# A two-pass graph layer: a smaller first block, another order at the start, and late slots in a ring half

## The chip, the cores and the metric

The kernel runs on one core of a Trainium2 chip. TensorE (PE in the rows) multiplies, and loads its weights on a queue of its own (PEld); VectorE is DVE, ScalarE is ACT, GpSimd is POOL, SyncE is SP. DMA queues move data between the chip's memory and the on-chip buffer. The metric is the device time of one execution in microseconds (us); lower is better.

## The reference

With 5120 nodes of 64 features, a dense 5120 x 5120 matrix `adj` in float32 (105 MB) and the identity `res = x`, the layer is

```python
u = par_u[0] * par_u[1] * (diag_u[:, None] * x[:nu] @ W_u) + x[:nu]
i = par_i[0] * par_i[1] * (diag_i[:, None] * x[nu:] @ W_i) + x[nu:]
e = jnp.concatenate([u, i], axis=0)
h = adj @ (adj.T @ e)
mu = jnp.mean(h, axis=-1, keepdims=True)
var = jnp.var(h, axis=-1, keepdims=True)
out = (h - mu) * jax.lax.rsqrt(var + 1e-05) * ln_gamma + ln_beta + x
result = _layernorm(x + out)
```

`adj` is used twice, as `adj.T @ e` and as `adj @ (...)`, and each of its bytes is read once from the chip's memory.

## The kernel before

The columns of `adj` are cut into ten blocks of 512 (`NB`, `W`). A block is loaded in ten loads of 1 MB, each with four panels of 128 rows (`NS` loads, `SUP` panels), into one of two halves of the buffer `ring`; so a half is loaded again every second block, once its panels have been transposed (L224). The SP queue issues all loads in order, after the two loads of `x` (L216, L217).

For each block b, PE first computes y = adj_b.T @ e: `multiply(b, s)` (L572) takes one load, two products of 256 columns for each of its panels, in the two column halves of the array. When the tenth load is done, DVE turns y out of the accumulators (`turn_y`, L445), and ACT writes it in 16 copies (`copy_y`, L316) to `y_rep`, in the form in which PE needs it as weights. Then PE computes adj_b @ y: `product(b, k)` (L606) needs adj_b transposed in blocks of 32 x 32, which DVE makes (`turn`, L437) into slots, 16 of them to a block (`SLOTS`): eight (`SA`) for the first 20 panels and eight for the others, called the block's two chunks here. Slots lie in the buffer `turned`, which holds four of them (`R`); a slot is written again when its product is done (L434). Only the slots of the last block lie in the half of `ring` that is loaded no more (L187 to L190). After a chunk, ACT copies its sums out (`move_sums`, L323, L329), and POOL adds them to `h_sums` (L251); both work by four groups, and a copy waits for the add two before it.

The order on PE is written out by hand: the two chunks of a block stand apart, with five loads of `multiply` behind each (L645 to L661). The engines are programmed apart, each with its own list, and meet at semaphores.

At the start, `e` is made in five batches of eight panels. PE transposes `x` (`turn_x`, L549), ACT copies that out (L302), PE multiplies with the weights (`embed`, L558), and DVE scales (L409), adds `x` (L413), reduces each row to its sum (L417) and takes the mean away (L419; the norm would take it away later). The four DVE instructions of a batch run one after another. Nine small DMAs of constants are issued by ACT (L282 to L292), one of them a broadcast of a row of 132 numbers to 128 partitions.

At the end come two layer norms, in four parts (`NORM`) over ACT, PE, DVE and POOL. `turn_h` (L634) and `sum_squares` (L642) of the first two parts stand between products of the last block, and DVE's `invert` of these parts (L471) stands ahead of the last two `turn`.

## Time and profile before

| | us |
|---|---|
| median of 3 runs | 417.71 |
| the runs | 416.29, 417.71, 419.99 |
| the profiled execution, its own time | 416.65 |
| its span | 414.4 |

The span is what the profiler sees, from the first to the last instruction; 2.25 us of the profiled execution's time lie around it. All times within the trace are counted from the span's start. The rows further down are of this one execution.

### The profile page before, as it was taken

Reading aid. Unit: us, or ns where it says so; the run is one execution under the profiler, and the core shown is the slowest. Engines: PE = TensorE matmul, PEld = TensorE weight load, DVE = VectorE, ACT = ScalarE, POOL = GpSimd, SP = SyncE. Lnnn points to the kernel's source line nnn. Section 1 sums busy time; section 2 is a strip of 40 time slices with the busy share of each in tenths; the row PEclk is TensorE's granted clock in tenths of the full one; section 3 lists DMA queues with packets and bytes.
Section 4 is the critical chain, followed back from the end, with each engine's and each line's share of the span. In section 5 each row is a group of like instructions: output and inputs, shape, how many; then the busy total and the mean of one; then the engine's idle time right before and its main releaser. Section 6 shows DMA issues by size and latency. Waiting matters only on the chain.

```text
span 414.4 us, 14699 instructions
## 1 busy us (share of the span) xinstructions
PE 381.1 (92%) x6864; PEld 246.9 (60%) x6864; DVE 262.0 (63%) x235; ACT 110.5 (27%) x279; POOL 81.0 (20%) x92
## 2 busy tenths in 40 slices
PE   0779999999999999999999999899999999999980
PEld 0646656666666676566566666666665665664660
DVE  1495290839466593947659395655939476489656
ACT  1200510701420170143016015201701430161362
POOL 0136000003030312304030330403133040302334
PEclk9989999999999999999999999999999999999995
DMA  8999999496976979697795969768796967000003
GB/s 242 384 387 386 387 385 385 164 392 236 362 266 249 321 251 391 234 332 253 259 359 203 392 219 355 278 236 301 261 391 238 339 250 261 2 3 3 2 3 127
DMA packets 56305, 108.68 MB, mean 262 GB/s; under 512 B 2218, under 2 KB 5034, under 8 KB 56244
## 3 DMA queue, kind: packets, MB, share of 16 engines
q1 hardware_dynamic: 55456, 107.49, 71.9%
q8 instruction: 54, 0.88, 0.9%
q10 hardware_dynamic: 788, 0.25, 0.4%
q14 instruction: 7, 0.06, 0.0%
HBM read 106.42 MB, written 1.31 MB: 260 GB/s over the span
## 4 chain that ended last, share of the span: by engine, by line
PE 83%; DVE 8%; issue 4%; ACT 2%; DMA 2%; POOL 1%; SPq 0%; DVEq 0%; POOLq 0%
PE psum L572 42%; PE psum L606 38%; DVE ring L437 3%; DMA x_all<-in_x_dram 2%; DVE turned L437 1%; ACT turned L360 1%; ACT y_rep L316 1%; POOL x_all L267 1%; PE psum L558 1%; DVE e_all L413 1%; PE psum L634 1%; DVE x_all L519 1%; PE psum L642 1%; DVE stat L417 1%; DVE e_all L419 1%
## 5 line engine op out<-in xcount | busy, mean ns | idle before, releaser
L437 DVE STREAM_TRANSPOSE turned<-ring 128x1280 f32<-128x1280 f32 x144 | 203.1, 1475 | 66.4 <-PE psum L606 66.2
L572 PE MATMUL psum<-ring,e_all 128*64 128x256 f32 x1600 | 178.3, 383 | 0.0
L606 PE MATMUL psum<-turned,y_rep 32*64 32x320 f32 x4608 | 164.8, 430 | 4.8 <-issue 4.4
L572 PEld LDWEIGHTS psum<-ring,e_all 128*64 128x64 f32 x1600 | 114.1, 138 | 64.5 <-issue 9.6
L606 PEld LDWEIGHTS psum<-turned,y_rep 32*64 32x64 f32 x4608 | 104.2, 132 | 62.3 <-issue 15.1
L251 POOL TENSOR_TENSOR h_sums<-h_new,h_sums 128x320 f32<-128x320 f32 x68 | 56.9, 867 | 286.4 <-ACT h_new L329 286.4
L316 ACT COPY y_rep<-y_own 32x256 f32<-32x256 f32 x160 | 64.4, 402 | 92.4 <-DVE y_own L445 90.5
L329 ACT COPY h_new<-psum 128x320 f32<-128x320 f32 x68 | 27.3, 427 | 169.0 <-PE psum L606 151.2
L445 DVE STREAM_TRANSPOSE y_own<-psum 128x256 f32<-128x256 f32 x10 | 4.5, 449 | 59.6 <-PE psum L572 59.6
L437 DVE STREAM_TRANSPOSE ring<-ring 128x1280 f32<-128x1280 f32 x16 | 22.5, 1474 | 0.1
L606 PE MATMUL psum<-ring,y_rep 32*64 32x320 f32 x512 | 20.8, 438 | 0.6
L606 PEld LDWEIGHTS psum<-ring,y_rep 32*64 32x64 f32 x512 | 10.0, 131 | 10.4 <-DVE ring L437 6.1
L558 PE MATMUL psum<-turned 128*128 128x128 f32 x40 | 6.5, 314 | 4.6 <-DVE e_all L419 4.6
L239 POOL TENSOR_TENSOR x_all<-x_all 128x512 f32<-128x512 f32 x5 | 5.2, 1038 | 26.5 <-DVE e_all L419 26.5
L549 PE MATMUL psum<-const_sb,x_all 128*128 128x128 f32 x20 | 4.2, 360 | 5.4 <-issue 5.4
L558 PEld LDWEIGHTS psum<-turned 128*128 128x128 f32 x40 | 5.8, 222 | 5.4 <-ACT turned L302 3.2
L409 DVE TENSOR_TENSOR turned<-psum,row_scale 128x512 f32<-128x512 f32 x5 | 3.4, 684 | 6.1 <-PE psum L558 6.1
L634 PE MATMUL psum<-gc,h_sums 128*128 128x128 f32 x40 | 5.2, 282 | 1.8 <-DVE h_sums L495 1.8
L549 PEld LDWEIGHTS psum<-const_sb,x_all 128*128 128x128 f32 x20 | 3.4, 191 | 5.4 <-issue 5.4
L634 PEld LDWEIGHTS psum<-gc,h_sums 128*128 128x128 f32 x40 | 4.7, 192 | 2.9 <-DVE h_sums L495 2.4
L242 POOL TENSOR_TENSOR x_all<-x_all,vec_sb 128x512 f32<-128x512 f32 x5 | 6.2, 1280 | 0.0
L267 POOL TENSOR_TENSOR x_all<-turned,x_all 128x512 f32<-128x512 f32 (+1 forms) x3 | 4.4, 1450 | 9.5 <-ACT turned L360 9.4
(41 smaller groups left out, 69.2 us busy)
## 6 DMA issues: line engine op xcount, KB each, us to landing
ring<-in_adj_dram SPq DMA_DIRECT2D x100, 1024.0 KB, 11.7
x_all<-in_x_dram SPq DMA_DIRECT2D x1, 768.0 KB, 7.4
out_dram<-x_all SPq DMA_DIRECT2D x2, 384.0 KB, 2.9
x_all<-in_x_dram SPq DMA_DIRECT2D x1, 512.0 KB, 4.6
out_dram<-x_all SPq DMA_DIRECT2D x2, 256.0 KB, 2.2
const_sb<-in_constants_dram ACTq DMA_DIRECT2D x1, 96.0 KB, 3.6
vec_sb<-in_vectors_dram ACTq DMA_DIRECT2D x1, 66.0 KB, 6.9
turned<-in_weights_dram ACTq DMA_DIRECT2D x4, 16.0 KB, 6.7
```

The source lines that it names most:

```text
L239: nc.gpsimd.tensor_tensor(x_batch(k), x_batch(k), x_batch(k), ALU.add).then_inc(x_doubled, 1)
L242: nc.gpsimd.tensor_tensor(by_panel(x_batch(k)), by_panel(x_batch(k)), on_panels(beta_sb, BATCH), ALU.add).then_inc(x2_ready, 1)
L251: nc.gpsimd.tensor_tensor(to, h_new[n % 2][:, :].rearrange("p (t i) -> p t i", i=Q), to, ALU.add).then_inc(h_added, 1)
L267: nc.gpsimd.tensor_tensor(rows_of(x_all, k), rows_of(gz_all, k), rows_of(x_all, k), ALU.add).then_inc(z_ready[k], 1)
L316: last = nc.scalar.copy(to[Q * g:Q * (g + 1), c, dh], of)
L329: nc.scalar.copy(h_new[n % 2][:, :].rearrange("p (t i) -> p t i", i=Q), sums_in(b, chunk, g)).then_inc(h_moved, 1)
L437: nc.vector.transpose(slot(n).rearrange("p (m t i) -> p t m i", i=Q, m=GA), of.rearrange("p t (m j) -> p t m j", j=Q)).then_inc(t_ready, 1)
L549: tr = pe.transpose(xt_ps[k % 2][:, j * P:(j + 1) * P], x_batch(k)[:, j * P:(j + 1) * P], ident)
L558: mm = pe.matmul(xw_ps[k % 2][:, j * P:(j + 1) * P], xt_sb[k % 2][:, j * P:(j + 1) * P], w2[:, g * P:(g + 1) * P], start=True, stop=True)
L572: mm = pe.matmul(y_ps(b)[D * c:D * (c + 1), 0:W // 2], e_all[:, t * D:(t + 1) * D], panels(b % 2)[:, t, W // 2 * c:W // 2 * (c + 1)], star ...
L606: mm = pe.matmul(h_ps(b, k // SA)[g][D * h:D * (h + 1), 0:PW], y_rep[b % 2][rows, m * D:(m + 1) * D], by_half[rows, i, h], start=(m == 0), ...
L634: mm = pe.matmul(g_ps(k)[:, i * P:(i + 1) * P], h_sums[:, at:at + P], gc2[:, :], start=True, stop=True)
```

## The change

There are eleven blocks instead of ten: two of 256 columns, which lie side by side in the first half of `ring`, and then nine of 512. So the first twenty loads have 0.5 MB each, in pieces of 1 KB where they were 2 KB, and `multiply` of these two blocks has products of 128 columns. Chunks of these blocks have four slots. `x` comes in five loads, each with its own semaphore, between the first loads of `adj`.

The parameters come as one row, which PE spreads over the partitions (`spread_vec`). ACT issues five DMAs. PE begins with eight products of zeros. The mean of `e` is taken away by POOL, and DVE makes only the scaled sums (L471, L473 of the new kernel). The first DVE turns of `adj` no longer wait for the last `e`. PE's list begins `multiply` of the first block as batches of `e` get ready, between the last `embed`.

PE's list from the last transposes of `x` to the first products, before (`L549` transposes x, `L558` is `embed`, `L572` is `multiply`, `L606` is `product`):

```order
L549 MATMUL psum<-const_sb,x_all 128x128 x4
L558 MATMUL psum<-turned 128x128 x8
L572 MATMUL psum<-ring,e_all 64x256 x96
L606 MATMUL psum<-turned,y_rep 64x320 x128
L572 MATMUL psum<-ring,e_all 64x256 x64
L606 MATMUL psum<-turned,y_rep 64x320 x128
L572 MATMUL psum<-ring,e_all 64x256 x40
```

And now (`L614` transposes x, `L623` is `embed`, `L638` is `multiply`, `L677` is `product`):

```order
L614 MATMUL psum<-ring,x_all 128x128 x4
L623 MATMUL psum<-ring 128x128 x4
L638 MATMUL psum<-ring,e_all 64x128 x16
L623 MATMUL psum<-ring 128x128 x4
L638 MATMUL psum<-ring,e_all 64x128 x80
L677 MATMUL psum<-turned,y_rep 64x320 x64
L638 MATMUL psum<-ring,e_all 64x128 x24
L677 MATMUL psum<-turned,y_rep 64x320 x64
L638 MATMUL psum<-ring,e_all 64x128 x40
L638 MATMUL psum<-ring,e_all 64x256 x16
L677 MATMUL psum<-turned,y_rep 64x320 x64
L638 MATMUL psum<-ring,e_all 64x256 x64
```

Ahead of the first product there stand 96 products of 256 columns before, and 96 of 128 now; the chunks of the first two blocks have half as many products.

DVE's list from the last batch of `e` to the first turns, before (`L437` is `turn`, `L445` is `turn_y`):

```order
L409 TENSOR_TENSOR turned<-psum,row_scale 128x512
L413 TENSOR_TENSOR e_all<-turned,x_all 128x512
L417 TENSOR_REDUCE stat<-e_all 128x8
L419 SCALAR_TENSOR_TENSOR e_all<-stat,e_all 128x512
L437 STREAM_TRANSPOSE turned<-ring 128x20x2x32 x4
L445 STREAM_TRANSPOSE y_own<-psum 128x256
L457 TENSOR_SCALAR gc<-const_sb,gamma_col 64x64
```

And now (`L489` is `turn`, `L499` is `turn_y`, `L504` copies half of y to `y_rep`, which ACT did alone):

```order
L462 TENSOR_TENSOR ring<-psum,row_scale 128x512
L467 TENSOR_TENSOR e_all<-ring,x_all 128x512
L471 TENSOR_REDUCE stat<-e_all 128x8
L473 TENSOR_SCALAR stat<-stat 128x8
L512 TENSOR_SCALAR gc<-ring,gamma_col 64x64
L513 MEMSET ones 64x1
L512 TENSOR_SCALAR gc<-ring,gamma_col 64x64
L513 MEMSET ones 64x1
L489 STREAM_TRANSPOSE turned<-ring 128x20x2x32 x4
L499 STREAM_TRANSPOSE y_own<-psum 128x128
L504 COPY y_rep<-y_own 32x4x32 x8
L489 STREAM_TRANSPOSE turned<-ring 128x20x2x32 x8
```

The first `turn_y` still stands behind four turns; the small work for `gc` has moved ahead of them.

In the last block but one, slots from its second chunk on lie in the half of `ring` that held it (`FREE`), 16 of them (`RSLOTS`), so these turns no longer wait for a product four slots back. DVE's list there, from the last but one `turn_y`, before:

```order
L445 STREAM_TRANSPOSE y_own<-psum 128x256
L437 STREAM_TRANSPOSE turned<-ring 128x20x2x32 x4
L437 STREAM_TRANSPOSE ring<-ring 128x20x2x32 x14
L471 RECIPROCAL y_rep<-y_rep 128x8
L471 RECIPROCAL y_rep<-y_rep 128x12
L437 STREAM_TRANSPOSE ring<-ring 128x20x2x32 x2
L495 TENSOR_TENSOR h_sums<-psum,h_sums 128x10x32 x4
```

And now (`L526` is `invert`, `L544` scales the first norm's rows, `L574` adds the last sums):

```order
L489 STREAM_TRANSPOSE turned<-ring 128x20x2x32 x12
L489 STREAM_TRANSPOSE ring<-ring 128x20x2x32 x9
L499 STREAM_TRANSPOSE y_own<-psum 128x256
L489 STREAM_TRANSPOSE ring<-ring 128x20x2x32 x15
L526 RECIPROCAL y_rep<-y_rep 128x8
L544 TENSOR_TENSOR turned<-psum,y_rep 128x512
L526 RECIPROCAL y_rep<-y_rep 128x12
L544 TENSOR_TENSOR turned<-psum,y_rep 128x768
L574 TENSOR_TENSOR h_sums<-psum,h_sums 128x10x32 x4
```

Nine turns now stand ahead of the last `turn_y`, where the wait for a slot has gone, and the two `invert` stand behind all turns. In the norms, the scaling of the first two parts goes from ACT (20 small instructions, L360 before) to DVE, one addition from POOL to DVE and one scaling from DVE to POOL. The core of the diff:

```diff
-    NB = N // W
-    MG = W // Q
+    WIDTH = [W // 2, W // 2] + [W] * (N // W - 1)
+    NB = len(WIDTH)
-    SA = MG // GA
-    SLOTS = 2 * SA
+    SA = [w // (GA * Q) for w in WIDTH]
+    FIRST = [2 * sum(SA[:b]) for b in range(NB + 1)]
+    HALF = [0] + [b % 2 for b in range(NB - 1)]
+    AT = [0, W // 2] + [0] * (NB - 2)
+    COLUMN = [sum(WIDTH[:b]) for b in range(NB)]
     R = 4
+    LAST, PREV = NB - 1, NB - 2
+    FREE = FIRST[PREV] + SA[PREV]
+    RSLOTS = NT * W // SLOT
+    NORM = [(0, 8), (8, 12), (20, 12), (32, 8)]
...
-            sp.dma_start(x_by_load[:, UB:], x_rows[:, UB:]).then_inc(x_in, 16)
+            def load_x(k):
+                sp.dma_start(x_by_load[:, 2 * k:2 * k + 2], x_rows[:, 2 * k:2 * k + 2]).then_inc(x_in[k], 16)
+
+
+            load_x(0)
+            load_x(1)
-                    if b >= 2:
-
-                        done = SA if SUP * (s + 1) <= PA else SLOTS
-                        sp.wait_ge(t_ready, (b - 2) * SLOTS + done)
-                    sp.dma_start(panels(half)[:, SUP * s:SUP * (s + 1)],
-                                 adj_rows[s, :, :, W * b:W * (b + 1)]).then_inc(a_in[half][s], 16)
+                    if b == 0 and 1 <= s < NBATCH - 1:
+                        load_x(s + 1)
+                    if b == 2 and s >= NS - 2:
+
+                        sp.wait_ge(e_ready, NBATCH)
+                        sp.wait_ge(tail_ready, 1)
+                    if b == 3:
+
+                        sp.wait_ge(t_ready, FIRST[2])
+                    elif b > 3:
+
+                        sp.wait_ge(t_ready, FIRST[b - 2] + (SA[b - 2] if SUP * (s + 1) <= PA else 2 * SA[b - 2]))
+                    sp.dma_start(panels(b)[:, SUP * s:SUP * (s + 1)],
+                                 adj_rows[s, :, :, COLUMN[b]:COLUMN[b] + WIDTH[b]]).then_inc(
+                                     a_in[HALF[b]][s] if b else a_first[s], 16)
...
             for k in range(NBATCH):
-                pool.wait_ge(e_ready, k + 1)
-                nc.gpsimd.tensor_tensor(x_batch(k), x_batch(k), x_batch(k), ALU.add).then_inc(x_doubled, 1)
+
+                pool.wait_ge(e_summed, k + 1)
+                e_k = by_panel(e_all[:, k * BATCH * D:(k + 1) * BATCH * D])
+                nc.gpsimd.tensor_tensor(e_k, e_k, on_rows(e_sum[k % 2]), ALU.add).then_inc(e_ready, 1)
+                add_sums(b, 0)
+                if b + 1 < NB:
+                    add_sums(b, 1)
+                if b == 2:
+                    double_x()
+                if 4 <= b < 4 + NBATCH:
+                    center_c(b - 4)
...
-            act.dma_start(const_sb[:, :], constants).then_inc(const_in, 16)
+            act.dma_start(const_sb, constants).then_inc(const_in, 16)
+            for h in range(2):
+                act.dma_start(w2[h * D:(h + 1) * D, :].rearrange("p (g c) -> p g c", g=2)[:, :, h * D:(h + 1) * D],
+                              weights.rearrange("(g d) c -> d g c", g=2)).then_inc(w_in, 16)
+            act.dma_start(vec_row, vectors).then_inc(vec_in, 16)
             act.dma_start(diag_sb.rearrange("s (a c) -> s a c", a=2),
                           diags.rearrange("(s a) c -> s a c", a=2)).then_inc(diag_in, 16)
-            act.dma_start(vec_sb[:, :], vectors.to_broadcast([P, 2 * D + 4])).then_inc(vec_in, 16)
-            for g in range(2):
-                for h in range(2):
-                    act.dma_start(w2[h * D:(h + 1) * D, g * P + h * D:g * P + (h + 1) * D],
-                                  weights[g * D:(g + 1) * D]).then_inc(w_in, 16)
-
-            for h in range(2):
-                act.dma_start(gamma_col[h * D:(h + 1) * D, :], vectors[:, 0:D].rearrange("o d -> d o")).then_inc(gamma_in, 16)
...
+            nc.vector.memset(zeros, 0.0).then_inc(zeros_made, 1)
+            nc.vector.memset(ones_row, 1.0).then_inc(ones_made, 1)
-            dve.wait_ge(vec_in, 16)
+            dve.wait_ge(vec_spread, 1)
+            nc.vector.tensor_copy(vec_sb[:, :], vec_ps).then_inc(vec_ready, 1)
+            dve.wait_ge(vec_ready, 1)
             nc.vector.tensor_tensor(par_prod, par[:, 0:4:2], par[:, 1:4:2], ALU.mult).then_inc(scale_ready, 1)
+            nc.vector.tensor_copy(gamma_col[:, :], gamma_ps).then_inc(gamma_ready, 1)
...
+                dve.wait_ge(x_in[k], 16)
                 e_k = e_all[:, k * BATCH * D:(k + 1) * BATCH * D]
-                nc.vector.tensor_tensor(e_k, e_tmp[k % 2], x_batch(k), ALU.add).then_inc(e_summed, 1)
-                dve.wait_ge(e_summed, k + 1)
-                if k >= 1:
-                    dve.wait_ge(e_ready, k)
-                nc.vector.tensor_reduce(e_sum, by_panel(e_k), AXIS.X, ALU.add).then_inc(e_meant, 1)
-                dve.wait_ge(e_meant, k + 1)
-                nc.vector.scalar_tensor_tensor(out=by_panel(e_k), in0=on_rows(e_sum), scalar=-1.0 / D, in1=by_panel(e_k),
-                                               op0=ALU.mult, op1=ALU.add).then_inc(e_ready, 1)
+                nc.vector.tensor_tensor(e_k, e_tmp[k % 2], x_batch(k), ALU.add).then_inc(e_added, 1)
+                dve.wait_ge(e_added, k + 1)
+                if k >= 2:
+                    dve.wait_ge(e_ready, k - 1)
+                nc.vector.tensor_reduce(e_sum[k % 2], by_panel(e_k), AXIS.X, ALU.add).then_inc(e_reduced, 1)
+                dve.wait_ge(e_reduced, k + 1)
+                nc.vector.tensor_scalar(e_sum[k % 2], e_sum[k % 2], -1.0 / D, None, ALU.mult).then_inc(e_summed, 1)
...
+                if n >= FREE + RSLOTS:
+                    dve.wait_ge(t_used, n - RSLOTS + 1)
+                elif n >= FREE:
+
+                    dve.wait_ge(t_ready, FREE if n < FREE + SA[PREV] else FIRST[LAST])
                 elif n >= R:
                     dve.wait_ge(t_used, n - R + 1)
...
-
-            dve.wait_ge(e_ready, NBATCH)
-            for k in range(R):
-                turn(0, k)
-            turn_y(0)
+                    dve.wait_ge(y_ready_a, 2 * b)
+                    if b <= 2:
+                        dve.wait_ge(y_ready_v, 2 * b)
+                nc.vector.transpose(y_own[:, 0:WIDTH[b] // 2], y_ps(b)[:, 0:WIDTH[b] // 2]).then_inc(y_turned, 1)
+                if b < 2:
+                    dve.wait_ge(y_turned, b + 1)
+                    for c in range(2):
+                        for g in range(4):
+                            last = nc.vector.tensor_copy(y_to(b, c, 1, g), y_of(b, c, 1))
+                        last.then_inc(y_ready_v, 1)
...
+            y_after = {R: 0, FIRST[1] + R: 1, FIRST[2]: 2}
+            for b in range(3, LAST):
+                y_after[FIRST[b - 1] + SA[b - 1] + R] = b
+
+            y_after[FIRST[LAST] + 1] = LAST
             for b in range(NB):
-                for k in range(R, SA + R):
+                for k in range(2 * SA[b]):
+                    if FIRST[b] + k in y_after:
+                        turn_y(y_after[FIRST[b] + k])
                     turn(b, k)
-                if 2 <= b < 2 + NBATCH:
-                    mean_c(b - 2)
-                if b + 1 < NB:
-                    turn_y(b + 1)
-                for k in range(SA + R, SLOTS):
-                    turn(b, k)
-                    if b == LAST and k == SLOTS - 3:
-
-                        invert(0)
-                        invert(1)
-                if b + 1 < NB:
-                    for k in range(R):
-                        turn(b + 1, k)
-
-
-            dve.wait_ge(t_used, NB * SLOTS)
-            dve.wait_ge(h_added, 8 * (NB - 1) - 8)
-            for g in range(4):
-                last = nc.vector.tensor_tensor(sums_of(1, g), sums_in(LAST, 1, g), sums_of(1, g), ALU.add)
-            last.then_inc(h_last, 1)
+                    if 3 <= b < 3 + NBATCH and k == SA[b] + R:
+                        mean_c(b - 3)
...
+            invert(0)
+            scale_g(0)
+            invert(1)
+            scale_g(1)
+
+
+            dve.wait_ge(t_used, FIRST[NB])
+            dve.wait_ge(h_added, 8 * LAST - 8)
+            for g in range(4):
+                last = nc.vector.tensor_tensor(sums_of(1, g), sums_in(LAST, 1, g), sums_of(1, g), ALU.add)
+            last.then_inc(h_last, 1)
+
             reduce_z(0)
+            invert_z(0)
+            reduce_z(1)
             invert(2)
             scale_g(2)
-            invert_z(0)
             add_c(2)
+            invert_z(1)
             invert(3)
             scale_g(3)
-            reduce_z(1)
+            add_c(3)
             reduce_z(2)
-            invert_z(1)
+            reduce_z(3)
             invert_z(2)
-            scale_z(2)
-            reduce_z(3)
             invert_z(3)
             scale_z(3)
...
-                pe.wait_ge(a_in[b % 2][s], 16 * (b // 2 + 1))
+                landed(pe, b, s)
+                cols = WIDTH[b] // 2
                 for t in range(SUP * s, SUP * (s + 1)):
                     for c in range(2):
-                        mm = pe.matmul(y_ps(b)[D * c:D * (c + 1), 0:W // 2], e_all[:, t * D:(t + 1) * D],
-                                       panels(b % 2)[:, t, W // 2 * c:W // 2 * (c + 1)], start=(t == 0), stop=(t == NT - 1))
+                        mm = pe.matmul(y_ps(b)[D * c:D * (c + 1), 0:cols], e_all[:, t * D:(t + 1) * D],
+                                       panels(b)[:, t, cols * c:cols * (c + 1)], start=(t == 0), stop=(t == NT - 1))
                 if s == NS - 1:
                     mm.then_inc(y_done, 1)
...
-            pe.wait_ge(x_in, 32)
-            pe.wait_ge(w_in, 64)
-            pe.wait_ge(w_zeroed, 1)
-            turn_x(0)
-            for k in range(NBATCH):
-                if k + 1 < NBATCH:
-                    turn_x(k + 1)
-                embed(k)
-
-            for s in range(NS):
-                multiply(0, s)
-
-            for s in range(2):
-                multiply(1, s)
...
-            for b in range(NB):
-                for k in range(SA):
+            def behind(b, *loads):
+                for s in loads:
+                    multiply(b, s)
+
+            def chunk(b, c):
+                for k in range(SA[b] * c, SA[b] * (c + 1)):
                     product(b, k)
-                if b + 1 < NB:
-                    for s in range(NS // 2 if b else 2, NS):
-                        multiply(b + 1, s)
-                for k in range(SA, SLOTS):
-                    product(b, k)
-                    if b == LAST and k == SA + 2:
+                    if b == LAST and c == 1 and k == SA[b] + 4:
                         turn_h(0)
                         turn_h(1)
-                    if b == LAST and k == SA + 3:
+                    if b == LAST and c == 1 and k == SA[b] + 5:
                         sum_squares(0)
                         sum_squares(1)
+
+
+            pe.wait_ge(zeros_made, 1)
+            for i in range(8):
+                mm = pe.matmul(zeros_ps, zeros, zeros, start=True, stop=True)
+            mm.then_inc(warmed, 1)
+
+
+            pe.wait_ge(const_in, 16)
+            turn_x(0)
+            turn_x(1)
+            pe.wait_ge(w_in, 32)
+            pe.wait_ge(w_zeroed, 1)
+            embed(0)
+            spread_vec()
+            turn_diag()
+            turn_x(2)
+            embed(1)
+            turn_x(3)
+            embed(2)
+            turn_x(4)
+            embed(3)
+            behind(0, 0, 1)
+            embed(4)
+            behind(0, 2, 3, 4, 5, 6, 7, 8, 9)
+
+
+            behind(1, 0, 1)
+            chunk(0, 0)
+            behind(1, 2, 3, 4)
+            chunk(0, 1)
+            behind(1, 5, 6, 7, 8, 9)
+            behind(2, 0, 1)
+            chunk(1, 0)
+            behind(2, 2, 3, 4, 5, 6, 7, 8, 9)
+            chunk(1, 1)
+            behind(3, 0, 1)
+            for b in range(2, NB):
+                chunk(b, 0)
+                if b + 1 < NB:
+                    behind(b + 1, *range(2 if b == 2 else 5, 10))
+                chunk(b, 1)
                 if b + 2 < NB:
-                    for s in range(NS // 2):
-                        multiply(b + 2, s)
+                    behind(b + 2, 0, 1, 2, 3, 4)
+
```

## Rows read from the trace of the kernel before

**Rows 1.** The page, its first lines: busy time and share by engine.

```profile
span 414.4 us, 14699 instructions
PE 381.1 (92%) x6864; PEld 246.9 (60%) x6864; DVE 262.0 (63%) x235; ACT 110.5 (27%) x279; POOL 81.0 (20%) x92
```

**Rows 2.** The chain that ended last, up to 110 us: start, us, what.

```profile
15.63 0.70 DVE turned L409
...
26.07 19.13 PE psum L572 x160
...
45.22 0.46 DVE y_own L445
...
49.06 7.76 PE psum L606 x215
...
73.12 8.80 PE psum L606 x256
81.92 8.78 PE psum L572 x80
...
108.28 6.61 PE psum L606 x180
```

**Rows 3.** The timeline of the first 60 us: start, us, what, idle before.

```profile
11.65 1.94 PE L549 MATMUL psum<-const_sb,x_all 128*128 128x128 f32 x8 [5.37 <-issue]
...
21.60 0.68 DVE L409 TENSOR_TENSOR turned<-psum,row_scale 128x512 f32<-128x512 f32 x1
...
24.71 0.68 DVE L409 TENSOR_TENSOR turned<-psum,row_scale 128x512 f32<-128x512 f32 x1
...
31.05 5.69 DVE L437 STREAM_TRANSPOSE turned<-ring 128x1280 f32<-128x1280 f32 x4
```

**Rows 4.** The DMA issues by line: count, KB each, us to landing.

```profile
ring<-in_adj_dram SPq DMA_DIRECT2D x100, 1024.0 KB, 11.7
...
x_all<-in_x_dram SPq DMA_DIRECT2D x1, 512.0 KB, 4.6
...
const_sb<-in_constants_dram ACTq DMA_DIRECT2D x1, 96.0 KB, 3.6
```

**Rows 5.** Groups by line and form: count, busy us, mean ns, idle before.

```profile
L572 PEld LDWEIGHTS psum<-ring,e_all 128*64 128x64 f32 x1600 | 114.1, 138 | 64.5 <-issue 9.6
...
L261 POOL TENSOR_TENSOR x_all<-x_all,stat 128x512 f32<-128x512 f32 x5 | 5.2, 1041 | 0.0
...
L642 PEld LDWEIGHTS psum<-ones,turned 128*128 128x128 f32 x40 | 4.7, 192 | 0.5 <-issue 0.5
...
L419 DVE SCALAR_TENSOR_TENSOR e_all<-stat,e_all 128x512 f32<-128x512 f32 x5 | 3.5, 692 | 0.2
...
L467 DVE TENSOR_SCALAR stat<-stat 128x8 f32<-128x8 f32 x5 | 1.8, 364 | 0.2
```

**Rows 6.** Windows: us, busy (count) by engine, granted clock, DMA share, GB/s.

```profile
5.00:6.00 1.00, 0.33 (x3) 0.36 (x4) 0.00 (x0) 0.00 (x0) 0.00 (x0) 1.00 1.09 344
...
20.00:24.90 4.90, 1.34 (x10) 0.97 (x8) 4.73 (x8) 0.58 (x1) 1.07 (x2) 1.00 1.05 386
...
26.40:29.80 3.40, 3.40 (x20) 1.96 (x17) 3.26 (x6) 0.00 (x0) 1.04 (x1) 0.50 1.05 387
```

**Rows 7.** The chain that ended last, from 362 us on.

```profile
362.75 1.35 PE psum L606 x32
...
371.38 14.02 DVE ring L437 x10
...
386.79 2.43 PE psum L634 x20
...
390.48 2.34 PE psum L642 x20
```

**Rows 8.** The timeline at 372 and at 397 us.

```profile
372.16 3.35 POOL L251 TENSOR_TENSOR h_sums<-h_new,h_sums 128x320 f32<-128x320 f32 x4 [14.29 <-ACT h_new L329]
...
397.62 1.68 DVE L495 TENSOR_TENSOR h_sums<-psum,h_sums 128x320 f32<-128x320 f32 x4 [1.50 <-PE psum L606]
```

212 lines of the change are left out of this document (116 added, 96 removed).

## The prediction

> **What bounds the kernel now.** I read the page first: PE is busy 381.1 of 414.4 us [rows 1]. The chain of waits then says where the rest lies, and that it is PE itself nearly throughout. Five loads of `multiply` take 8.78 us, a chunk of eight `product` 8.80 [rows 2], and these two alternate. PE falls short of that in three places. First, the start: `multiply` begins at 26.07, and until then DVE's chain for `e` ends last, from 15.63 on, a batch each 24.71 - 21.60 = 3.11 us [rows 2, 3]; PE is busy 1.34 of 4.9 us there while data arrive at 386 GB/s [rows 6]. Second, the first y: from 45.22 to 49.06 PE has two loads of other work and then waits for ACT's copies [rows 2]. Third, the end: in the chain, `turn` on DVE ends last from 371.38 on [rows 7]. From 362.75 to the last sums, which DVE starts at 397.62, PE does 24 products (26.4 at 1.10), transposes for 2.43 and sums of squares for 2.34 [rows 7, 8], which is 31.2 of 34.9. Behind that the norms take 414.4 - 397.6 = 16.8.
>
> So the change must be read in these stretches. In the middle the two lists have the same phases, and I cost it at nothing: from the second chunk of the first full block on (b = 2), PE's list is that of before from the second chunk of b = 1.
>
> **The start, to the first product.** In the new kernel PE needs the constants, the first x and the weights. Constants landed at 0.75 + 3.6 = 4.4; the first 512 KB of x 4.6 after their issue, and half of it is enough now, so about 4.5 [rows 4]. Two batches of transposes are 1.94 [rows 3], so 6.5; the weights stand second on ACT's queue now and should be there. `embed` 0 is half of such a group, 1.0; spreading the row and turning the diagonals I take at 1.2 together, two scalings at 0.5. DVE's chain then begins at 9.2 and not at 15.6; I bound this by 8.0 (all of it at the pace of the quickest such groups) and 11.
>
> A batch on DVE loses L419, 0.69, and gains a product of eight numbers, 0.36 [rows 5]: 3.11 - 0.33 = 2.78. The first has no POOL beside it, about 2.4; so five end at 9.2 + 2.4 + 4 x 2.78 = 22.7. POOL's addition has the form of L261, 1.04 [rows 5], and lies beside the next batch; the last `e` is ready at 23.8. PE's first half block is worked off in pieces of eight panels between, so it ends some 2 us later, 25.8. But y is turned only behind four `turn` on DVE: 22.7, 0.6 for gc, 5.69 [rows 3], so 29.0. With half of y's width (0.3) and four copies of half the size on ACT (0.3 each, while DVE does the other four), the first product starts at 30.6. DVE sets this, with a slack of 3 us for PE and for the loads; from 27.8 on, when PE has done two loads of the second block, it waits.
>
> Before, that product started at 49.06 [rows 2], 18.5 later. But PE had by then done ten loads and two, which is 12 x 1.756 = 21.1 us of work; now it has done ten and two of half the size, 10.5. What is gained is 18.5 - 10.5 = 8.0.
>
> **From there to the common order.** Both orders meet where 3 x 512 columns of `multiply` and one and a half block of products are done: before at 108.28 [rows 2]. The new list from 30.6: four chunks of 4.4 (17.6), one of 8.8, 8 half loads of the second block (7.0), and 20 whole loads, of blocks three and four (35.1): 68.5 us. Two things come on top.
>
> - *Weight loads.* A pass over 256 columns takes 8.78/40 = 0.220 us; with 128 it would be 0.110. But its two weight loads of 64 columns occupy the load queue 114.1/800 = 0.143 us, and a load of 128 columns with hardly a product behind it runs at 4.7/40 = 0.118 [rows 5]. So 128 columns may be bound by the loads: 0 to 0.033 us a pass, and with two passes a panel 64 for the 32 panels outside the waits, 0 to 2.1 us. I take 1.0, near the 0.118 (0.5) with some of the waiting.
> - *ACT's copies.* The second chunk of block two is only 4.4 long, with two loads (3.5) behind it. In these 7.9 us ACT has to copy the third y (0.45 for the turn, then 16 copies; eight of them take the 3.4 us between 45.7 and 49.06 [rows 2], so 6.7) and then four sums at POOL's pace, of which the last is copied some 2.6 us on (POOL's four take 3.35 [rows 8]). That is 9.7, and each group of the next chunk waits for its copy: 1.8 us, which no longer block shows.
>
> 68.5 + 1.0 + 1.8 = 71.3, so 101.9; before lost 1.2 of its own between (58.0 us of phases in 59.2) to stalls of issue, of which I leave the new kernel half, 0.6. The orders meet at 102.5, and 108.3 - 102.5 = 5.8 us are gained.
>
> Loads don't set this, by 344 GB/s for pieces of 1 KB at 5 to 6 us (x, beside ACT's small DMAs) and 386 for 2 KB [rows 6]. x, small data and 20 half loads are 12.0 MB, of which some 0.3 are there at 4; the rest at 4 + 11.7/0.344 = 38, and the third block (10.5 MB at 386) 27.2 us later, at 65, where PE begins its last load at about 67.
>
> The Trainium skill, DMA: Bandwidth & Descriptors, section Rules for kernel authors, speaks against half loads: full bandwidth wants 1 MiB or more a DMA. Its fit (same page, Anatomy of one DMA) has 2.0 us fixed for each; one after another, ten more loads would by that estimate cost 20 us. The trace shows a load landing 11.7 us after its issue [rows 4], at 1.05 MB/386 = 2.7 us a load four of them in flight, so a fixed part lies beside other loads.
>
> The same skill, TensorE: Matmul & The Clock Gate, section LDWEIGHTS, has columns/1.2 ns for a weight load: 53 ns for 64 columns, 107 for the two. By that estimate they fit under the 110 and the 1.0 us would be 0; the row's 143 disagrees.
>
> **The end.** From `FREE` on no turn waits for a slot. If PE enters the first chunk of the last block but one at T, DVE has its first eight slots by T + 7, nine more turns (1.475 each) by T + 20.3, the last y at T + 20.8 and the other fifteen by T + 42.9; PE wants the last slot at T + 17.6 + 31.2 - 1.1 = T + 47.7. DVE leads by 5 us, so the stretch falls from 34.9 to 31.4 with a small stall: 3.5 gained. `invert` behind all turns costs nothing then. What is late next is PE alone.
>
> **The norms.** ACT's 20 small scalings go to DVE, two instructions that fit ahead of the last sums since DVE is done early. Behind the last sums the same steps go through the same four engines; one POOL addition becomes shorter on DVE, and one scaling moves to POOL beside DVE's. I take 1.0 gained, with 2.5 gained and 2 lost as ends.
>
> **Sum.** 5.8 + 3.5 + 1.0 = 10.3. The span is 404.1, the execution 416.65 - 10.3 = 406.3. The median of before is 1.1 above its profiled execution, with a spread of 3.7 over three runs, so I leave the forecast at 406.3 and widen the upper end.
>
> **The rivals.**
>
> *The clock falls in the first wait.* Before, it was granted at 0.50 (1.2 of 2.4 GHz) from 26.4 to 29.8, after the stretch of little work [rows 6]. The new kernel has sparse work until 13 and the wait at 27.8. Half the clock for 3.4 us is 1.7 us lost, twice over 3.4: 408 to 409.7. For it: that row. Against it: PE has more to do between batches now than 1.34 of 4.9. This lies within the range.
>
> *The start is quicker.* If DVE's chain begins at 8.0, POOL doesn't hold DVE up (2.5 a batch), weights cost nothing and the norms gain 2.5: 1.2 + 1.1 + 1.0 + 1.5 more, 401.5.
>
> *Loads of 1 KB pieces become the bound, and the kernel is slower.* One place decides: PE's last load of block three, wanted at 67.3, so the first 11.7 MB behind 4.0 must be through 27.2 us earlier, at 40.1. That is 324 GB/s. At a rate r the delay is 11.7/r - 36.1: the gain is eaten at 252 GB/s, and 1% is lost at 231 (421). For it: x's pieces lie side by side in memory, these are 20 KB apart, and where whole rows of before lay 20 KB apart they came in twice the size. Against it: 344 with the same size [rows 6]. At 300 it is 409.
>
> *The early turns gain nothing.* If turns and the products that read the same half of `ring` hold each other up, the end stays at 34.9: 409.8.
>
> **How the numbers follow.** The forecast's mechanism, 403 to 408.5: 0.55. A quicker start, 400 to 403: 0.13. The clock 0.10, the end without gain 0.05, a mild load bound (300 GB/s) 0.05, all three 408 to 412.5. A strong load bound 0.06 and a stall that I don't see 0.06, above 412.5; 0.05 of these lie above 421. The range leaves out these last two and a bit of the quick one: 400.5 to 412. 1% (4.2 us) is about what a measurement can tell from no change here. Faster by over 1% (below 413.5): 0.89; within: 0.06; slower: 0.05.
>
> **What would show it.** Right: L462 starts near 9, its batches lie 2.8 apart, the first L677 starts near 30.6 and waits for y; the first product of the first 512-column block waits for ACT some 1.8; the 24 last products run without DVE's gaps, in 31 us. Wrong: PE waits for a DMA at L638 ahead of 70 us; half-width passes above 0.15; the clock at 0.50 past 13 us; a longer way from the last sums to the end than 17 us.

## The result and the profile after

The changed kernel takes 412.48 us (median of 4 runs, 411.29 to 414.31), the kernel before 417.69 (4 runs, 416.29 to 419.99): a ratio of 0.9885, with a 95% interval of 0.9836 to 0.9934. It is faster by 1.15%, where the forecast was 406.3, or 2.7% below that median; the measured median lies 0.5 us above the upper end of the range. The profiled execution took 414.31, the longest of the four. Of ten later runs of the kernel (e1_again) two were disturbed, and the comparisons leave them out, but the trace of e1_again is of one of these two.

The page of the changed kernel, its first lines and the granted clock in 40 slices; their counterpart before is [rows 1]:

```profile
span 412.5 us, 15127 instructions
PE 389.0 (94%) x7046; PEld 260.3 (63%) x7046; DVE 265.5 (64%) x258; ACT 107.8 (26%) x267; POOL 92.3 (22%) x105
...
PEclk9998999998999999999999999999999999999975
```

PE is busy for 7.9 us more than before, though `adj` asks for the same columns of products as before: either they run more slowly, or there is more of something. The clock's line has two weak places ahead of 100 us, and a longer one at the end.

The chain of waits up to 118 us (start, us, what) has its counterpart in [rows 2, 3]:

```profile
9.96 0.70 DVE ring L462
...
12.21 0.70 DVE ring L462
...
14.81 0.69 DVE ring L462
...
23.90 5.69 DVE turned L489 x4
29.59 0.21 DVE y_own L499
...
31.09 6.26 PE psum L677 x128
37.35 2.77 PE psum L638 x48
40.12 4.49 PE psum L677 x128
...
45.63 0.32 issue
...
57.77 13.99 PE psum L638 x128
...
81.61 4.02 PE psum L677 x111
85.63 0.30 issue
85.93 4.67 PE psum L677 x127
90.60 1.90 issue
92.49 0.92 PE psum L677 x6
93.41 15.45 PE psum L638 x128
108.86 8.80 PE psum L677 x256
```

Up to the first product it went nearly as forecast: DVE's chain begins at 9.96 (forecast 9.2), its second batch lies 2.25 behind the first (2.4), the third 2.60 behind the second (2.78), the turns begin at 23.90 (23.3), and the first product starts at 31.09 (30.6), 18.0 us earlier than before. From there on equal work takes unequal time. The first chunk takes 6.26, the next of the same 128 products 4.49; the eight whole loads take 13.99 at 57.77 and 15.45 at 93.41. PE stands still for 1.90 at 90.60, for no wait that the profile knows (`issue` in the chain; called a stop of issue below). The common order is met at 108.86; the kernel before met it at 108.28. In this execution the whole gain of the start is gone again.

Windows of the same trace (us, busy and count by PE, PEld, DVE, ACT and POOL, granted clock, DMA share, GB/s) have their counterpart in [rows 6]:

```profile
31.50:35.00 3.50, 3.50 (x66) 2.09 (x58) 1.70 (x2) 0.75 (x3) 0.00 (x0) 0.51 1.09 348
35.00:42.00 7.00, 7.00 (x178) 5.18 (x170) 4.71 (x4) 1.41 (x4) 0.00 (x0) 1.00 1.07 372
...
93.00:96.40 3.40, 3.40 (x19) 1.74 (x18) 1.51 (x1) 1.60 (x4) 2.44 (x3) 0.50 1.07 392
...
397.00:412.50 15.50, 6.62 (x32) 6.53 (x31) 8.44 (x14) 3.74 (x10) 3.99 (x3) 0.50 0.25 85
```

The slow pieces of work are stretches at a granted clock of 0.5, the lower level of 1.2 GHz. The first stretch begins behind PE's wait for y, the second behind the stop of 1.90, the third behind PE's wait for the last sums. The kernel before had one such stretch early [rows 6], where PE had little to do, and one at the very end.

The timeline (start, us, engine, line, what, idle before and its releaser) at the first product and at the third y:

```profile
27.11 1.09 PE L638 MATMUL psum<-ring,e_all 128*64 128x128 f32 x16 [0.31 <-DMA ring<-in_adj_dram]
...
31.09 5.18 PE L677 MATMUL psum<-turned,y_rep 32*64 32x320 f32 x96 [2.89 <-ACT y_rep L371]
...
79.76 0.77 PE L677 MATMUL psum<-turned,y_rep 32*64 32x320 f32 x8
...
80.79 4.83 PE L677 MATMUL psum<-turned,y_rep 32*64 32x320 f32 x115 [0.27 <-ACT h_new L384]
```

PE waited 0.31 for a load at 27, so the loads had no slack there, where the prediction left them 3 us. At 79.76 the second block of 256 columns hands over to the first of 512: twelve products (0.4 us at 8.80/256) are spread over the 1.85 us up to 81.61, because ACT's copies come late. That is the stall forecast at 1.8, with 1.4.

The chain of the last stretch, whose counterpart is [rows 7, 8]:

```profile
362.79 22.80 PE psum L677 x672
...
391.60 2.42 PE psum L677 x64
...
394.05 1.70 DVE h_sums L574 x4
...
395.78 2.07 PE psum L691 x12
397.85 2.35 PE psum L699 x12
400.20 1.92 PE psum L691 x8
402.12 1.51 PE psum L699 x8
```

The 672 products run in one piece, without DVE's gaps: from 362.79 to the last sums at 394.05 it is 31.3 instead of 34.9, a gain of 3.6 (forecast 3.5). Behind the last sums it is 412.5 - 394.05 = 18.45, where it was 16.8: PE's last transposes and sums of squares take 7.85 at half the clock. Between the two ends, from 108.86 to 362.79, lie 253.9 us, before 254.5: nothing, as forecast.

### The profile page after: what moved, and what is told of

Read it like the earlier page. It is cut to its first block, busy times and chain, and to the rows that moved or that the text cites. A ratio compares the mean times of both kernels' runs of the same rounds, so it can differ in the third digit from the quotient of the medians.

```text
span 412.5 us, 15127 instructions
## 1 busy us (share of the span) xinstructions
PE 389.0 (94%) x7046; PEld 260.3 (63%) x7046; DVE 265.5 (64%) x258; ACT 107.8 (26%) x267; POOL 92.3 (22%) x105
## 4 chain that ended last, share of the span: by engine, by line
PE 82%; DVE 10%; issue 2%; ACT 2%; DMA 1%; POOL 0%; ACTq 0%; DVEq 0%
PE psum L638 40%; PE psum L677 39%; DVE turned L489 5%; ACT y_rep L371 2%; PE psum L691 2%; PE psum L699 1%; DMA ring<-in_weights_dram 1%; DVE e_all L467 1%; DVE stat L471 1%; DVE ring L462 1%; DVE stat L520 0%; DVE h_sums L574 0%; POOL h_sums L313 0%; DVE x_all L563 0%; DVE y_rep L554 0%
## 5 line engine op out<-in xcount | busy, mean ns | idle before, releaser
L489 DVE STREAM_TRANSPOSE turned<-ring 128x1280 f32<-128x1280 f32 x136 | 192.6, 1477 | 63.2 <-PE psum L677 63.1
L638 PE MATMUL psum<-ring,e_all 128*64 128x256 f32 (+1 forms) x1760 | 180.0, 363 | 1.4 <-POOL e_all L288 0.6
L677 PE MATMUL psum<-turned,y_rep 32*64 32x320 f32 x4352 | 160.3, 434 | 8.1 <-issue 4.7
L638 PEld LDWEIGHTS psum<-ring,e_all 128*64 128x64 f32 x1760 | 120.6, 138 | 61.7 <-issue 12.5
L677 PEld LDWEIGHTS psum<-turned,y_rep 32*64 32x64 f32 x4352 | 99.3, 133 | 65.2 <-issue 16.8
L313 POOL TENSOR_TENSOR h_sums<-h_new,h_sums 128x320 f32<-128x320 f32 x76 | 63.6, 870 | 280.6 <-ACT h_new L384 280.6
L371 ACT COPY y_rep<-y_own 32x256 f32<-32x256 f32 (+1 forms) x160 | 62.7, 392 | 94.8 <-DVE y_own L499 92.9
L499 DVE STREAM_TRANSPOSE y_own<-psum 128x256 f32<-128x256 f32 (+1 forms) x11 | 4.6, 418 | 61.3 <-PE psum L638 61.3
L489 DVE STREAM_TRANSPOSE ring<-ring 128x1280 f32<-128x1280 f32 x24 | 33.7, 1473 | 0.3
L677 PE MATMUL psum<-ring,y_rep 32*64 32x320 f32 x768 | 26.6, 429 | 0.0
L677 PEld LDWEIGHTS psum<-ring,y_rep 32*64 32x64 f32 x768 | 16.8, 132 | 8.7 <-DVE ring L489 0.4
L699 PEld LDWEIGHTS psum<-ones,turned 128*128 128x128 f32 x40 | 6.8, 262 | 0.5 <-issue 0.5
L623 PE MATMUL psum<-ring 128*128 128x128 f32 x40 | 5.5, 280 | 1.5 <-DMA ring<-in_weights_dram 1.5
L699 PE MATMUL psum<-ones,turned 128*128 128x2 f32 x40 | 6.7, 295 | 0.0
L623 PEld LDWEIGHTS psum<-ring 128*128 128x128 f32 x40 | 4.9, 191 | 1.9 <-DMA ring<-in_weights_dram 1.7
```

Of the source, the lines that this page charges most:

```text
L313: nc.gpsimd.tensor_tensor(to, h_new[n % 2][:, :].rearrange("p (t i) -> p t i", i=Q), to, ALU.add).then_inc(h_added, 1)
L371: last = nc.scalar.copy(y_to(b, c, dh, g), y_of(b, c, dh))
L489: nc.vector.transpose(slot(n).rearrange("p (m t i) -> p t m i", i=Q, m=GA), of.rearrange("p t (m j) -> p t m j", j=Q)).then_inc(t_ready, 1)
L499: nc.vector.transpose(y_own[:, 0:WIDTH[b] // 2], y_ps(b)[:, 0:WIDTH[b] // 2]).then_inc(y_turned, 1)
L623: mm = pe.matmul(xw_ps[k % 2][:, j * P:(j + 1) * P], xt_sb[k % 2][:, j * P:(j + 1) * P], w2[:, g * P:(g + 1) * P], start=True, stop=True)
L638: mm = pe.matmul(y_ps(b)[D * c:D * (c + 1), 0:cols], e_all[:, t * D:(t + 1) * D], panels(b)[:, t, cols * c:cols * (c + 1)], start=(t == 0) ...
```

## The experiments

All ratios are to the kernel before, run on the same chip beside it.

**The changed kernel again (e1_again).** No edit.

> The changed kernel unaltered, for a second profile. Theory (clock): PE's waits ahead of the first product, and again ahead of the last norm parts, are followed by a fall of the granted clock to 0.50, each time, at 31 and at 396 us; the stall of issue at 90 us and the fall behind it are of one execution and need not come back, so the span may be up to 3 us shorter than 412.5. Rival (fixed stalls): all three falls and the stall of 1.9 us stand in the same places, span 412 to 413. Median 411 to 413 by both.

Measured: 411.52 (median of the eight runs that are compared, 408.98 to 413.50), ratio 0.9886 [0.9863, 0.9909]. The result stands. In its trace a stop stands near 90 again, 1.62 at 92.00, but no fall behind it: the eight loads take 13.96. Together with the first four, the runs order themselves by the mean clock that each was granted: five at 0.973 or below take 411.96 to 414.31, three at 0.984 or above 408.98 to 410.50. So 2 to 3 us of one kernel's spread go with its clock, though not strictly: 0.969 took 411.96 and 0.973 took 413.50.

**Idle products ahead of the first chunk (e2_fill_start).** Nobody reads what they compute, here and in the other experiments with `fill`.

```diff
+            def fill(n):
+                for i in range(n):
+                    pe.matmul(zeros_ps, e_all[:, 0:P], e_all[:, 0:P], start=True, stop=True)
...
             behind(1, 0, 1)
+            fill(10)
             chunk(0, 0)
```

> Ten products of 128 x 128 that nobody reads stand in PE's wait ahead of the first product. Clock theory: no fall of the clock at 31 us, the first chunk takes 4.5 instead of 6.3 us, and the time falls by 1.5 to 2 us against the changed kernel. Rival (paid back): the first chunk is quicker, but the third y or the copies on ACT near 80 us hold PE up by as much more, and the time stays within 0.5 us.

Measured: 412.56, ratio 0.990 [0.9869, 0.9931]: no gain. The chain:

```profile
31.05 4.49 PE psum L677 x128
...
43.63 1.28 issue
...
58.13 13.99 PE psum L638 x128
```

The first chunk takes 4.49 and its fall is gone, but PE now stands still for 0.53 at 38.09 and 1.28 at 43.63. So the eight whole loads begin 27.08 behind the first product, and in the changed kernel 57.77 - 31.09 = 26.68: here the fall cost nothing that came back without it. The stop at 90 is down to 0.31. This execution (410.06) is one of the two fastest of six. In other runs of this kernel the clock was no better than without the edit (mean 0.978 for both).

**Idle products ahead of the last norms (e3_fill_end).**

```diff
+            def fill_tail(n):
+                for i in range(n):
+                    pe.matmul(vec_ps[:, 0:P], e_all[:, 0:P], e_all[:, 0:P], start=True, stop=True)
...
+            pe.wait_ge(sd_ready, 1)
+            fill_tail(6)
             for k in range(2, 4):
                 turn_h(k)
                 sum_squares(k)
```

> Six products that nobody reads stand in PE's wait for the last sums. Clock theory: the transposes and sums of squares of the last two norm parts go from 7.9 us back to 4.7, the last sum of squares ends 3 us earlier behind the last sums, and the time falls by 2 to 3 us. Rival (order of the norm's steps): DVE and POOL are as late without the fall, and the time falls by less than 1 us.

Measured: 411.32, ratio 0.988 [0.9855, 0.9904]: no gain that can be told, though in the trace the time behind the last sums is down from 18.45 to 409.3 - 393.1 = 16.2. That alone doesn't show that the idle products did it: the traces of e2, e4, e9 and e13, which have none there, have 16.2 to 16.3 too, and the other seven without them 18.0 to 18.8.

**Both (e10_fills_only).** The two edits above together, nothing else.

> The changed kernel with idle products in both waits, ten ahead of the first product and six ahead of the last norm parts, and nothing else. Theory (clock): a fall that is kept away from one place happens at the other, which is why each alone gave little; with both the clock is at 0.98 or above and the time falls by 2.5 to 3.5 us, to 409. Rival (each alone gave nothing, both give nothing): within 1 us of the changed kernel, and the gain of the kernel with all changes came from its waits.

Measured: 409.81 (5 runs), ratio 0.9825 [0.9796, 0.9854]; all five runs were granted 0.984 to 0.988, where the changed kernel has 0.968 to 0.985. Against 0.9886 that is 2.5 us, at the lower end of what the clock theory expected; the two intervals don't meet, but the two ran on different chips (see e12). The chain:

```profile
30.58 4.57 PE psum L677 x128
...
42.78 1.28 issue
...
57.28 13.99 PE psum L638 x128
...
88.96 0.57 issue
...
387.56 4.10 PE psum L677 x64
...
391.68 1.69 DVE h_sums L574 x4
```

The first chunk and the norms (407.9 - 391.68 = 16.2) are quick. But as in e2 a stop of 1.28 takes the place of the first fall: the eight loads begin 26.70 behind the first product, where it was 26.68. The stop near 90 has shrunk to 0.57, with no fall behind it. A fall is left at 387.5, over the last 64 products, which take 4.10 instead of 2.42. The common order is met at 104.81. So the 2.5 us are not the clock's alone; the shorter stop is in them.

**The first y one slot earlier (e4_y_first).**

```diff
-            y_after = {R: 0, FIRST[1] + R: 1, FIRST[2]: 2}
+            y_after = {R - 1: 0, FIRST[1] + R: 1, FIRST[2]: 2}
```

> DVE turns the first y behind three of its turns of adj and not behind four. Clock theory with DVE as the bound of the first product: that product starts 1.2 us earlier, at 29.9, the wait ahead of it is 1.7 us instead of 2.9; the time falls by 1.2 us, and by 3 if the clock then holds. Rival (loads bound the start): the first product starts earlier, but PE waits for loads of the second or third block instead, 0 to 0.5 us.

Measured: 410.04, ratio 0.9858 [0.9836, 0.988], about 1.2 us; the interval meets that of e1, so this is pointed to, not shown. DVE turns y behind three slots, at 29.10, and the first product starts at 30.61; PE's wait for y is halved to 1.45, and a fall comes behind it all the same (6.23 for the first chunk). PE's last load ahead of it ends at 28.06 + 1.09 = 29.15, so no more than the 1.45 that are left is to be had here. Near 90:

```profile
90.71 1.90 issue
...
93.37 13.96 PE psum L638 x128
```

**The late slots undone (e5_late_undone).**

```diff
-    FREE = FIRST[PREV] + SA[PREV]
+    FREE = FIRST[LAST]
...
-            for b in range(3, LAST):
+            for b in range(3, NB):
...
-            y_after[FIRST[LAST] + 1] = LAST
```

> The changed kernel with its late slots as before: only the last block's slots lie in the half of ring, those of the block before it in the four slots of turned, and the last turn_y stands where the others do; the inversions stay behind all turns. Theory (slots): the 3.6 us that the last stretch gained come from turns that no longer wait for slots, so they are lost again, the last stretch takes 34.9 and the time rises by 3.5 us. Rival (inversions): DVE lost 3.7 us to its wait for the two inversions ahead of the last two turns, and that order is kept; 20 turns from the last turn_y at 1.475 end some 30 us on, as PE's products do, and the time rises by 1 us or less.

Measured: 417.46, ratio 1.0012 [0.9992, 1.0032]. Without this part the change gains nothing. The chain of the end:

```profile
369.13 16.80 DVE ring L489 x12
...
393.33 4.12 PE psum L676 x64
...
397.47 1.69 DVE h_sums L573 x4
```

DVE's turns are what ends last again, as in [rows 7]. The stretch from 360.5 to the last sums takes 37.0 where it was 31.3; 1.7 of these 5.7 are a fall of the clock on the last 64 products, which PE reaches after waiting.

**Two more loads ahead of the third block (e6_loads_ahead).** They stand between the third y and the chunk that waits for ACT.

```diff
-            behind(3, 0, 1)
+            behind(3, 0, 1, 2, 3)
...
-                    behind(b + 1, *range(2 if b == 2 else 5, 10))
+                    behind(b + 1, *range(4 if b == 2 else 5, 10))
```

> Four instead of two loads of the fourth block stand ahead of the first chunk of the third one, and six instead of eight behind it. Theory (ACT's copies): PE no longer waits there for the sums, which are 1.8 us late now; the time falls by 1.8 us. Rival (loads or code set that stretch): the loads of the fourth block are not there yet, or the stall of issue behind it grows; the time falls by less than 0.7 us.

Measured: 409.71, ratio 0.9838 [0.9823, 0.9852], 2.0 us better than the changed kernel. The chain:

```profile
76.77 7.06 PE psum L638 x64
83.83 7.70 PE psum L677 x218
91.53 0.72 issue
```

The chunk starts at once and ACT is off the chain. The stop of issue has shrunk from 1.90 to 0.72, so not all of the 2.0 is ACT's wait.

**The small means of the norm ahead of y (e7_mean_ahead).** In three chunks of the changed kernel DVE's `mean_c` lies on the chain, and they take 9.25 instead of 8.80.

```diff
+                    if 3 <= b < 3 + NBATCH and k == SA[b] + R:
+                        mean_c(b - 3)
                     if FIRST[b] + k in y_after:
                         turn_y(y_after[FIRST[b] + k])
                     turn(b, k)
-                    if 3 <= b < 3 + NBATCH and k == SA[b] + R:
-                        mean_c(b - 3)
```

> DVE's means for the last norm stand ahead of its turn_y, in its wait for the products, and not behind the first turn after it. Theory: 0.75 us on DVE in the tightest part of five chunks cost 0.45 each there (the chunks of 9.25 us go to 8.8) and 2.2 in all; the time falls by 2. Rival (hidden): stalls of issue fall into the same chunks and take the place, less than 0.7.

Measured: 412.15, ratio 0.9894 [0.9874, 0.9914]: no gain. In the trace all three chunks are back at 8.80, and the middle (252.1 against 253.9) is shorter by 1.9, although a stop has grown from 0.76 to 1.58:

```profile
251.76 8.80 PE psum L677 x256
...
274.91 1.58 issue
```

The end of this execution gives most of it back: from 360.5 on it takes 51.0, in the changed kernel 412.5 - 362.8 = 49.7, with the clock down from 389.8 already.

**All of them (e8_together).** The edits of e4, e6 and e7, six idle products at the start and six at the end.

> All at once: six products that nobody reads in the wait ahead of the first product and six in the wait for the last sums, the first y behind three turns, four loads ahead of the third block's first chunk, the means ahead of turn_y. Theory (clock and waits add up): the granted clock over the span returns to 0.98 to 0.985, and the time falls by 5 to 7 us against the changed kernel, to 405 to 407. Rival (code loading and the place of the clock's falls decide): the clock varies from run to run between 0.97 and 0.985 as now, and the time falls by 2 to 3.

Measured: 405.51 (4 runs), ratio 0.9737 [0.9723, 0.9751]. It beats both kernels, as the theory expected. The 406.3 that was forecast for the change is reached only with these further edits.

**The same without idle products (e9_no_fill).**

> The kernel of all changes together (405.5 us) without its two groups of idle products: the first y behind three turns, four loads ahead, the means ahead of turn_y remain. Theory (clock): the granted clock over the span is 0.97 to 0.98 again, with falls at 31 us and ahead of 400, and the time is 2.5 to 4 us above the kernel with the idle products, 408 to 409.5. Rival (the waits that were taken away explain it): clock or not, the time is 405 to 406.5.

Measured: 406.79 (6 runs, 403.21 to 407.58), ratio 0.9743 [0.9704, 0.9782]. Granted clocks from 0.973 to 0.989, and again the best run has the best clock. The time lies between the two expectations, nearer the rival: most of e8's gain comes from the three edits without idle products. The chain:

```profile
89.42 0.54 issue
...
102.31 8.80 PE psum L677 x256
...
387.36 1.69 DVE h_sums L574 x4
```

**The same with idle products at the start alone (e11_no_end_fill).**

> The kernel of all changes together without the six idle products at the end; those at the start stay. Theory (clock): the last transposes and sums of squares run at half the clock in most executions, the time is 1.5 to 3 us above 405.5. Rival (start decides): the clock fell at the end only as an aftermath of nothing at the start, so the time stays within 0.7 us of 405.5.

Measured: 406.76 (5 runs), ratio 0.975 [0.9721, 0.9779], by the ratio a little above e8 and e9, and not to be told from either. In its trace the clock is down from 389.2 to the end. The idle products at the end are worth 0.5 us here by the ratios (0.975 against 0.9737), inside the noise.

**PE's list shifted (e12_shift).** To see whether the stop near 90 is the loading of PE's instructions.

```diff
-            pe.wait_ge(zeros_made, 1)
+            for i in range(20):
+                pe.wait_ge(zeros_made, 1)
             for i in range(8):
                 mm = pe.matmul(zeros_ps, zeros, zeros, start=True, stop=True)
```

> The changed kernel with twenty further waits for zeros_made at the head of PE's list, all satisfied while PE has nothing else to do; no product, copy or load is moved, so only the place of each later PE instruction within the blocks in which they are loaded shifts. Theory (the 1.6 to 1.9 us in which PE waits for nothing near 90 us is the loading of its instructions): the stall leaves 90 us, shrinks below 1.2 or moves to another place, and the instruction queue's 16 KB packets come at other times; the time is 0 to 2 us below the unchanged kernel (ratio to before 0.984 to 0.989). Rival (the stall belongs to the work there, the copies of y or a wait that the profile does not name): it stays at 90 to 92 us with 1.5 or more, and the time stays at 0.986 to 0.991.

Measured: 412.93, ratio 0.9921 [0.9894, 0.9948], and the stop stays, 1.61 at 91.38. The ratio is above what either side expected: 0.0035, or 1.5 us, above that of e1, which ran on another chip, for a kernel that is all but the same. So ratios from different chips may differ by that much here. The theory's expectation failed; but the edit shifted little. The two packets of the instruction queue ahead of the stop begin after 1170 and 1345 of PE's products, and began after 1178 and 1349: 8 and 4 of the 175 between them. So this run decides nothing on the cause. The traces themselves say more. Windows of 0.1 us show the packet that precedes the stop, in the changed kernel from 89.80 to 89.90 and in e9 from 87.40 to 87.50 (packets, MB, share of the time; the share differs only in its last digit):

```profile
q8 instruction: 1, 0.02, 68.1%
```

```profile
q8 instruction: 1, 0.02, 68.2%
```

There are 55 such packets of 16 KB in the span of the changed kernel, 3.5 to 13 us apart. The packet starts at 89.87 in the changed kernel, and PE goes on at 92.49, 2.62 later. In e9 it starts at 87.46, earlier in PE's list, and PE goes on at 89.96, 2.50 later: the stop is 0.54 instead of 1.90. Over all 15 traces of this study PE has 69 stops of more than 0.4 us between 33 and 380 us; 68 of them end 2.2 to 2.7 us after the last such packet began, and the other one is the wait of [rows 2] for the first y.

**Two of the three (e13_y_and_loads).** The edits of e4 and e6.

> The changed kernel with the first y turned one slot earlier (as in e4) and the two more loads ahead of the third block (as in e6), without the earlier means. Alone the two gave ratios of 0.9858 and 0.9838, where the unchanged kernel gave 0.9886: 1.2 and 2.0 us. Theory (the gains add up, and the earlier means are worth nothing more once PE does not lose its time elsewhere): 0.981 +- 0.002, 408.7. Rival (the earlier means are worth their 2 us, which e7 hid behind a stall of issue at 275): also 0.981 here, but then e9 with all three at 0.974 owes 0.007 to the means. Rival (the three edits help through the clock and the stall at 90, not through their waits): 0.974 to 0.977 here without the means, 406 to 407.

Measured: 407.28 (6 runs), ratio 0.9801 [0.9765, 0.9836]. That is what the two give when added (0.981). So e9 owes its further 0.006, some 2.4 us, to the earlier means, which in e7 alone showed 1.9 in the middle of the trace and nothing in the time. The intervals of e9 and e13 overlap, and the two ran on different chips (see e12), so this is pointed to, not shown.

## Why the prediction was wrong, step by step

**What held.** The start to the first product: 31.09 for 30.6, though partly by luck: DVE's chain begins 0.8 late and its five batches take 0.9 less (the product of eight numbers costs half of the 0.36 that was put in), so they end at 22.60 for 22.7; then the small work for `gc` takes 1.3 for 0.6. The late slots: 3.6 for 3.5, and e5 shows that the change lives on them. ACT's stall at the third y: 1.4 for 1.8, and e6 takes it away. The middle: 0.6, forecast as nothing. Loads of 1 KB pieces were no bound: they came at 348 GB/s (the window at 31.5), where the rival needed 252 to eat the gain and 231 to make the kernel 1% slower; PE waited 0.31 for them once, so the 3 us of slack were not there. The Trainium skill (DMA: Bandwidth & Descriptors, Rules for kernel authors) wants 1 MiB or more a DMA for the full bandwidth, and the trace agrees so far as 0.5 MB loads have 348 GB/s where those of 1 MB have 386. The 20 us estimated from that page's fixed part are not there: half loads land 9.2 us after their issue, at 0.52 MB/348 = 1.5 us a load six of them in flight. That page gives its fit for DMAs that GpSimd issues, and these come from the SP queue. Of the weight loads the chain has 2.77 for 24 passes of 128 columns, 0.115 a pass: 0.3 us lost in all and not 1.0, so the trace is nearer to the Trainium skill's column rule (TensorE: Matmul & The Clock Gate, LDWEIGHTS), by which there would be no loss, than to the 1.0 that I took between that and the row's busy time.

**The step that failed** is the one from the first product to the common order. In its sum the stops of issue stood at 0.6 and the clock at nothing. It gave 102.5, and it is 108.86 in the profiled execution; so the 5.8 us of gain that the sum rests on came out as none there. The 6.4 us in between, by the chain of this one execution:

- the first product 0.5 late;
- the clock: 6.26 - 4.49 = 1.8 in the first chunk, 15.45 - 13.99 = 1.5 behind the stop, 3.2 together;
- stops of issue: 0.32 (at 45.63), 0.30 and 1.90, which is 1.9 above the 0.6 allowed;
- the products of the chunk at 81.61, between and behind its stops, run slower than 8.80/256: 9.61 for 244, which is 1.2;
- less 0.4 and 0.7 of ACT's stall and the weight loads, which were put too high.

That is 5.7; of the 0.7 left, some 0.3 are the half chunks, which take 4.49 where 4.4 was put in.

The cut at 57.77, where the eight whole loads begin, shows how much of this is the clock's. From the first product to there the prediction's phases are 23.7 (three chunks of 4.4, eight half loads, two whole ones), and it took 26.68. PE's list for this stretch is the same in all 14 traces of the changed kernel and its variants. In eight of them the clock falls in the first chunk (6.19 to 7.45 for 128 products); the stretch takes 26.3 to 27.4, with no stop of issue above 0.72. In the other six (e2, e8, e9, e10, e11, e13) the first chunk takes 4.49 to 4.57; a stop of 0.99 to 1.55 stands near 43, and the stretch takes 26.4 to 27.1. So the fall and the stop take each other's place here, and the 3 us are lost either way: the 1.8 in the list above is where this execution lost them, not what a full clock would give back. From 57.77 on the phases with the wait for ACT are 46.6, and the changed kernel took 51.09. Traces without a fall behind the stop near 90 (e1, e4, e5, e12) take 48.9 to 49.5, those with a stop of 0.31 to 0.57 (e2, e10) 47.3 to 47.5. There the length of the stop and the fall behind it are both lost time.

*The clock* was among the rivals, with 1.7 to 3.4 us and a chance of 0.10, for the first wait alone. The falls at 90 and at the end were in no term and no rival. What spoke against that rival (PE has more to do between batches) was true of the wrong place: the clock fell behind PE's wait for y of 2.89, which the forecast itself had put there. It fell a second time behind the stop at 90 and a third in the wait for the last sums. The length of a wait alone does not decide it: behind 1.45 us of waiting for y it fell in e4, and behind 1.9 in e9 it did not. Over five runs, idle products in two places are worth 2.5 us together (e10), the shorter stop at 90 included. That either alone gives nothing measurable (e2, e3) has no full explanation: e2 got new stops of issue in exchange, and the falls at the end come and go between executions. The Trainium skill (TensorE: Matmul & The Clock Gate, What's actually happening) puts the penalty of the clock's ramp below 1% of a typical kernel's span and advises against fitting a count of cold products. The 2.5 of 412 lie inside that figure, but they are a quarter of the gain that was forecast.

*The stops of issue* were costed at half of the 1.2 of before. In all seven traces in which the chunk at 81 still waits for ACT and no idle products stand ahead (the changed kernel, e1, e3, e4, e5, e7, e12) there is one of 1.6 to 1.9 near 90; in the other seven, with loads moved ahead or with idle products, it is 0.3 to 0.9. The changed kernel's stops came to 2.5 in this stretch, so the trace of before, with its 1.2, did not price them. Their ends lie 2.2 to 2.7 us behind the start of a packet of the instruction queue, so that they are the loading of instructions is well borne out, but no experiment made or removed one by that alone. What decides their length stays open, since e12 shifted too little.

**The norms** were a term of 1.0, with 2 lost as the other end. They came to 1.6 lost, all of it the clock: at the full one (e3, e10) they take 16.2, a gain of 0.6. In e10 the fall then came earlier, over the last 64 products, and took 1.7 of that back.

**The whole.** The profiled execution took 414.31, 8.0 above the forecast: 6.4 up to the common order and 2.6 in the norms, less 0.5 in the middle, 0.1 at the late slots and 0.4 in the time around the span. The median of 412.48 is 1.8 below it, within the spread of one kernel, so its 6.2 can't be divided more finely than this. How much of it is the clock and how much the stops is not shown, since no run moved one without the other. The upper end of the range took in one fall at the first wait and not the stops with the falls at 90 and at the end.

## What to carry to other kernels

When an edit takes work away ahead of a bound engine, price each wait that stays twice, once as the wait and once as the half clock that may follow it. Then ask what else would hold the engine up there at the full clock: in the first chunks here stops of issue took back what the clock gave. A new order of instructions draws new stops, up to 1.9 us each here, and they or a fall of the clock can hide an edit of 1 or 2 us (e2, e7). So judge several small edits together (e8, e9) before one that gave nothing alone is thrown away.
